# The front of a decoder layer: batch order of the first normalisation, logarithm and exponential in place of a power, and one load in two

**Profile.** One profiled execution on the slowest core, in us unless ns is written; L12 is line 12 of the kernel. 1 busy time (PEld: TensorE's weight loads), 2 busy tenths in 40 slices (PEclk: granted clock), 3 DMA queues, 4 the chain that ended last, 5 costly groups with the idle time before them and its releaser, 6 DMA issues.

```text
span 83.4 us, 1467 instructions; the slowest of 8 cores (82.9 to 83.4 us)
## 1 busy us (share of the span) xinstructions
PE 75.3 (90%) x530; PEld 55.4 (66%) x530; DVE 57.9 (69%) x161; ACT 34.6 (42%) x80; POOL 39.3 (47%) x63
## 2 busy tenths in 40 slices
PE   3989968999998999999999999986999969989970
PEld 3979835297463566675764447875998959976830
DVE  1196689579999989999989767056263545977530
ACT  6002536388577898755274404300110014372520
POOL 2033172198989849999999972220000020500300
PEclk9999999999999999999999999999999999999999
DMA  0979999999960000000000000000000000000001
GB/s 5 277 155 258 309 302 330 283 370 336 329 247 28 8 0 0 4 0 0 0 4 0 0 0 0 8 0 0 0 0 0 0 0 8 0 0 0 0 0 63
DMA packets 3319, 6.93 MB, mean 83 GB/s; under 512 B 496, under 2 KB 1520, under 8 KB 3184
## 3 DMA queue, kind: packets, MB, share of 16 engines
q1 hardware_dynamic: 3312, 6.84, 26.6%
HBM read 6.71 MB, written 0.13 MB: 82 GB/s over the span
## 4 chain that ended last, share of the span: by engine, by line
PE 50%; POOL 13%; DVE 11%; DMA 10%; SPq 7%; issue 4%; ACT 0%; DVEq 0%; ACTq 0%; POOLq 0%
DMA rows<-in_packed 10%; PE PS L365 9%; SPq L257 7%; PE PS L448 7%; PE PS L464 5%; POOL v_half L785 5%; PE PS L534 5%; PE PS L341 4%; PE PS L540 4%; PE PS L518 2%; PE PS L473 2%; PE PS L419 2%; PE PS L432 2%; POOL v_part L774 2%; POOL w_v L799 1%
## 5 line engine op out<-in xcount | busy, mean ns | idle before, releaser
L931 DVE SCALAR_TENSOR_TENSOR xc<-PS,small,xc 128x446 f32<-128x446 f32 (+2 forms) x30 | 19.1, 672 | 1.7 <-ACT xc L595 1.4
L341 PE MATMUL PS<-before_own 128*128 128x128 f32 x122 | 17.9, 299 | 1.7 <-DVE before_own L878 1.3
L341 PEld LDWEIGHTS PS<-before_own 128*128 128x128 f32 x122 | 16.8, 213 | 2.3 <-DVE before_own L878 1.3
L365 PE MATMUL PS<-hT,w_x 128*128 128x448 f32 x36 | 15.3, 547 | 0.0
L365 PEld LDWEIGHTS PS<-hT,w_x 128*128 128x128 f32 x36 | 6.3, 190 | 4.5 <-issue 4.0
L633 ACT ACTIVATE xc<-xc 128x448 f32<-128x448 f32 x10 | 5.6, 584 | 6.0 <-DVE xc L931 6.0
L595 ACT ACTIVATE xc<-PS,small 128x448 f32<-128x448 f32 x10 | 6.3, 630 | 2.8 <-PE PS L365 1.6
L762 POOL TENSOR_TENSOR rs<-ve,mhalf 128x2 f32<-128x2 f32 x4 | 3.0, 742 | 8.1 <-DVE ve L889 8.1
L838 POOL TENSOR_TENSOR src<-xsd,ex_slot 128x512 f32<-128x512 f32 x6 | 6.3, 1081 | 0.0
L884 DVE BATCH_NORM_STATS2 st<-x_all 128x6 f32<-128x256 f32 x8 | 3.0, 418 | 4.0 <-DMA x_all<-in_packed 3.8
L983 DVE TENSOR_TENSOR past_src<-PS,w_past 128x512 f32<-128x512 f32 x8 | 5.4, 681 | 0.3 <-PE PS L464 0.3
(11 more groups left out here) (167 smaller groups left out, 137.6 us busy)
## 6 DMA issues: line engine op xcount, KB each, us to landing
x_all<-in_packed SPq DMA_DIRECT2D x4, 256.0 KB, 4.9
experts_w<-in_packed SPq DMA_DIRECT2D x1, 1024.0 KB, 12.6
w_x<-in_packed SPq DMA_DIRECT2D x1, 640.0 KB, 8.5
w_z<-in_packed SPq DMA_DIRECT2D x1, 512.0 KB, 8.3
w_out_sb<-in_packed SPq DMA_DIRECT2D x1, 512.0 KB, 9.2
w_qk<-in_packed SPq DMA_DIRECT2D x1, 512.0 KB, 11.7
cb_m<-in_packed SPq DMA_DIRECT2D x1, 448.0 KB, 9.3
rows<-in_packed SPq DMA_DIRECT2D x1, 288.0 KB, 8.6
```

Source lines behind the costliest of these rows:

```text
L341: pe.matmul(PS[:, WARM_BANK, 0:P], before_own[:, :], before_own[:, :], start=True, stop=True)
L365: mm = pe.matmul(unit_psum(n), w_x[:, M_AT[m], kd, :], hT[:, kd, 2 * pair:2 * pair + 2, 0:PAST], start=(kd == 0), stop=(kd == KD - 1))
L931: dve.scalar_tensor_tensor(mine[:, :, tap:], unit_psum(n)[:, :, 0:PAST - tap], conv_w[:, m, HALO - tap:TAPS - tap], mine[:, :, tap:], ALU. ...
```

**Starting point.**

| what | value |
|---|---|
| median of three runs | 85.86 us |
| the profiled execution's own time | 85.26 us |
| its span (slowest core) | 83.4 us |
| spans of the 8 cores | 82.9 to 83.4 us |
| TensorE matmul busy | 75.3 us (90%) |
| VectorE busy | 57.9 us (69%) |
| ScalarE busy | 34.6 us (42%) |
| GpSimd busy | 39.3 us (47%) |

**Task.**

```python
x = x + ssm(layernorm(x), W_in, conv_w, dt_bias, A_log, D, norm_w, W_out)
x = x + experts(layernorm(x), token_ids, ctx, ctx, ctx)
x = x + routed_attention(layernorm(x), conv_w, Wq, Wk, Wv, Wg, router_w, Wout)

# layernorm: (x - mean) / sqrt(var + 1e-5)
# ssm: zxbcdt = x @ W_in.T; xBC = silu(causal_conv4(xBC)); dt = softplus(dt_raw + dt_bias)
#      scan over positions of B, C, dt, A = -exp(A_log); y = (Y + D*xs) * silu(z)
#      rms norm of y, then @ W_out.T
# routed_attention: the head sums of Wv and of Wv * (router difference) are needed
#      before v and the router logits can be projected from the third norm
```

**Patch.** Four things are done together. Batch 0 is normalised by VectorE before the statistics of batch 1 are taken. The reciprocal deviation is exp(-ln(var + eps)/2) on ScalarE in two instructions, instead of an addition on VectorE and a power on GpSimd. Units 0 and 1, for batches 0 and 1, are projected in four parts, one batch each, placed between the transposes; unit 1 was one piece after all transposes. The weight tile of unit 1 (128 KB) is taken out of the 640 KB load w_x and is a load of its own ahead of it. The numbers of warming matmuls go from 10, 6, 2, 2 to 11, 2, 2, 2, at other places.

```diff
@@ -52,7 +52,7 @@
 UNIT_BANKS = (6, 7, 2)
 
 
-WARM_START, WARM_GATE, WARM_NORM, WARM_MASK, WARM_ROUTE, WARM_VALUES, WARM_HEADS = (10, 6, 2, 2), (2, 1), 8, 2, 6, 4, (3, 3)
+WARM_START, WARM_GATE, WARM_NORM, WARM_MASK, WARM_ROUTE, WARM_VALUES, WARM_HEADS = (11, 2, 2, 2), (2, 1), 8, 2, 6, 4, (3, 3)
 
 
 PAIR_AT = [sum(B - d for d in range(lag)) for lag in range(B)]
@@ -60,7 +60,7 @@
 
 
 LOADS = (("x0", C * D), ("ident", P), ("x1", C * D), ("w_b", KD * P), ("x2", C * D), ("small", SMALL), ("x3", C * D),
-         ("w_x", (MX - 1) * KD * P), ("w_dt", KD * H), ("decay_masks", NDECAY * OWN), ("w_z", KD * HID), ("w_v", KD * DV),
+         ("w_x1", KD * P), ("w_x", (MX - 2) * KD * P), ("w_dt", KD * H), ("decay_masks", NDECAY * OWN), ("w_z", KD * HID), ("w_v", KD * DV),
          ("rows", H + 2 * DV), ("cb_masks", (NS + 1) * P), ("x_own", D), ("w_out", MZ * D), ("ctxT", E * KD * D),
          ("w_qk", KD * 4 * DK), ("w_g", KD * DV), ("heads", (KD + 1) * P), ("w_out3", KD * D))
 LOAD_AT = {name: (P * sum(w for _, w in LOADS[:i]), width) for i, (name, width) in enumerate(LOADS)}
@@ -172,6 +172,7 @@
         og = sb("og", KD, P)
 
         in_x = [sem(f"in_x{b}") for b in range(B)]
+        in_wx1, var_logs = sem("in_wx1"), sem("var_logs")
         before_own_set, hT_own_ready = sem("before_own_set"), sem("hT_own_ready")
         in_ident, in_dt, in_wb, in_wx, in_small, in_rows, in_decay, in_z, in_cbm, in_own, in_out, in_experts, in_w3, in_heads, in_last = sems(
             "in_ident in_dt in_wb in_wx in_small in_rows in_decay in_z in_cbm in_own in_out in_experts in_w3 in_heads in_last")
@@ -270,7 +271,8 @@
             load(flat(x_all[:, 2, :, :]), packed("x2"), in_x[2])
             load(small[:, :], packed("small"), in_small)
             load(flat(x_all[:, 3, :, :]), packed("x3"), in_x[3])
-            load(w_x[:, 1:, :, :].rearrange("p m k n -> p (m k n)"), packed("w_x"), in_wx)
+            load(flat(w_x[:, 1, :, :]), packed("w_x1"), in_wx1)
+            load(w_x[:, 2:, :, :].rearrange("p m k n -> p (m k n)"), packed("w_x"), in_wx)
             load(flat(w_dt[:, :, :]), packed("w_dt"), in_dt)
             load(flat(decay_m[:, :, :]), packed("decay_masks"), in_decay)
             load(flat(w_z[:, :, :]), packed("w_z"), in_z)
@@ -341,10 +343,17 @@
                     pe.matmul(PS[:, WARM_BANK, 0:P], before_own[:, :], before_own[:, :], start=True, stop=True)
 
             keep_warm(WARM_START[0])
-            pe.wait_ge(rstd_ready, 1)
-            keep_warm(WARM_START[1])
-            pe.wait_ge(var_ready, 2)
-            keep_warm(WARM_START[2])
+
+            def fill(n, b):
+
+                m, pair = UNITS[n]
+                pe.wait_ge(in_wx1 if n else in_wb, 16)
+                pe.wait_ge(hT_sb, b + 1)
+                for kd in range(KD):
+                    mm = pe.matmul(unit_psum(n)[:, b, :], w_x[:, M_AT[m], kd, :], hT[:, kd, b, 0:PAST],
+                                   start=(kd == 0), stop=(kd == KD - 1))
+                if b:
+                    mm.then_inc(past_ps, 1)
 
             def own_channels(group):
 
@@ -387,20 +396,17 @@
 
             pe.wait_ge(in_ident, 16)
             transpose_h(0)
+            keep_warm(WARM_START[1])
+            fill(0, 0)
+            keep_warm(WARM_START[2])
+            transpose_h(1)
             keep_warm(WARM_START[3])
-            transpose_h(1)
-
-            pe.wait_ge(in_wb, 16)
-            for b in range(2):
-                pe.wait_ge(hT_sb, b + 1)
-                for kd in range(KD):
-                    mm = pe.matmul(unit_psum(0)[:, b, :], w_x[:, M_AT[MB], kd, :], hT[:, kd, b, 0:PAST],
-                                   start=(kd == 0), stop=(kd == KD - 1))
-            mm.then_inc(past_ps, 1)
+            fill(0, 1)
+            fill(1, 0)
             transpose_h(2)
             transpose_h(3)
+            fill(1, 1)
             pe.wait_ge(in_wx, 16)
-            past_channels(1)
             step_sizes()
             own_channels(0)
             own_channels(1)
@@ -596,16 +602,32 @@
                                scale=conv_w[:, m, HALO:TAPS]).then_inc(past_taps[0], 1)
 
 
+            def deviation(b):
+
+                act.wait_ge(var_ready, b + 1)
+                act.activation(ve[:, b, :], mv[:, b, :, 1], ACT.Ln, bias=eps_col[:, :]).then_inc(var_logs, 1)
+                act.wait_ge(var_logs, b + 1)
+                act.activation(rs[:, b, :], ve[:, b, :], ACT.Exp, scale=-0.5).then_inc(rstd_ready, 1)
+
+            def hT_copy(b):
+                act.wait_ge(hT_ps, b + 1)
+                act.activation(hT[:, :, b, :], PS[:, b % 2, :].rearrange("p (k t) -> p k t", k=KD), ACT.Copy)\
+                   .then_inc(hT_sb, 1)
+
+            act.wait_ge(pool_const, 2)
+            deviation(0)
+            hT_copy(0)
+            deviation(1)
             act.wait_ge(shift_ready, 1)
             act.activation(x_all[:, 1, 0, :], x_all[:, 1, 0, :], ACT.Identity, scale=rs[:, 1, 0:1], bias=shift[:, :])\
                .then_inc(h_ready_act, 1)
-            for b in range(B):
-                if b == 2:
-                    act.wait_ge(in_small, 16)
-                    first_tap(0)
-                act.wait_ge(hT_ps, b + 1)
-                act.activation(hT[:, :, b, :], PS[:, b % 2, :].rearrange("p (k t) -> p k t", k=KD), ACT.Copy)\
-                   .then_inc(hT_sb, 1)
+            hT_copy(1)
+            deviation(2)
+            deviation(3)
+            act.wait_ge(in_small, 16)
+            first_tap(0)
+            hT_copy(2)
+            hT_copy(3)
 
             def own_first_tap(group):
                 act.wait_ge(own_ps, group + 1)
@@ -756,10 +778,6 @@
             pool.memset(one_col[:, :], 1.0).then_inc(pool_const, 1)
             pool.memset(dta_from[:, :, PAST:], 0.0).then_inc(pool_const, 1)
             pool.memset(w_heads[:, :, PAST:], 0.0).then_inc(pool_const, 1)
-            pool.wait_ge(pool_const, 2)
-            for b in range(B):
-                pool.wait_ge(var_ready, b + 1)
-                pool.tensor_tensor(rs[:, b, :], ve[:, b, :], mhalf[:, :], ALU.pow).then_inc(rstd_ready, 1)
             for b in range(B):
                 pool.wait_ge(hT_sb, b + 1)
                 pool.tensor_copy(hT_own[:, :, b * OWN:(b + 1) * OWN], hT[:, :, b, PAST:]).then_inc(hT_own_ready, 1)
@@ -883,10 +901,9 @@
                 for c in range(C):
                     dve.bn_stats(st[:, b, c, :], x_all[:, b, c, :]).then_inc(stats, 1)
                 for c in range(C):
-                    dve.wait_ge(stats, b * (2 * C) + c + 1)
-                    dve.bn_aggr(mv[:, b, c, :], st[:, b, c, :]).then_inc(stats, 1)
-                dve.wait_ge(stats, (b + 1) * (2 * C))
-                dve.tensor_scalar(ve[:, b, :], mv[:, b, :, 1], EPS, None, ALU.add).then_inc(var_ready, 1)
+                    dve.wait_ge(stats, b * C + c + 1)
+                    ins = dve.bn_aggr(mv[:, b, c, :], st[:, b, c, :])
+                ins.then_inc(var_ready, 1)
 
             def normalised(b, tiles=range(C)):
                 dve.wait_ge(rstd_ready, b + 1)
@@ -902,8 +919,8 @@
                    .then_inc(shift_ready, 1)
 
             token_stats(0)
+            normalised(0)
             token_stats(1)
-            normalised(0)
             shifted(1)
             normalised(1, (1,))
             token_stats(2)
@@ -1195,7 +1212,7 @@
         "w_out3": by_partition(np.asarray(L0_ffn_Wout)),
     }
     w_x = shared.pop("w_x").reshape(P, -1)
-    shared |= {"w_b": w_x[:, 0:KD * P], "w_x": w_x[:, KD * P:]} | constants
+    shared |= {"w_b": w_x[:, 0:KD * P], "w_x1": w_x[:, KD * P:2 * KD * P], "w_x": w_x[:, 2 * KD * P:]} | constants
     in_maps = []
     for core in range(NCORES):
         end = (core + 1) * OWN
```

**Outcome.** Faster: a run takes 0.87% less time than it did.

The changed kernel took 85.18 us (median of four runs, 85.04 to 85.25), the kernel before 85.93 us beside it (85.85 to 86.0). The ratio is 0.9913, with a 95% interval of 0.9884 to 0.9941: 0.87% faster. In all ratios and medians of this document executions are left out in which the cores of one die were disturbed by a lower clock.

What follows compares the result with a forecast made beforehand. TensorE's waits bound the kernel up to about 15 us, but the chain ending last ran through the rows load, GpSimd's w_heads and TensorE's transposes. Sum: 85.86 + 0.0 (front) + 0.2 (later rows), about 86.0 us, between 85.5 and 86.5.

Steps and rivals of the forecast that it cites:

- the gate: TensorE's transposes at 26.78 us wait for GpSimd's w_heads, done at 26.73; predicted to move with rows, 0.1 to 0.4 us later.
- The front becomes shorter, the step sizes begin 1 to 1.5 us earlier: Work up to the step sizes at 15.02 us: they and VectorE's and ScalarE's work begin 1 to 1.5 us earlier.
- TensorE waited only 0.3 us for w_heads, so the gain from the front is about zero: At TensorE's wait for w_heads: TensorE arrives a microsecond earlier but stands there, so the term is 0.0 us.
- rows lands 0.1 to 0.4 us later through the added load: Load queue, rows landing at 16.14 us: one more load ahead delays rows and the end; 0.2 us in the sum.
- The way to the other side: GpSimd beside VectorE, or the rows load: shorter operations or no later landing, ending at 85.5 us; faster by over 0.2%: 0.27.

Runs made afterwards that it cites:

- the norm's part: Kernel before plus only the change's statistics, ScalarE deviations and batch order; units and loads as before: 85.45 us, ratio 0.9964.
- the units' part: Kernel before plus only unit 1 projected batch by batch between the transposes, its weight tile loaded alone: 85.46 us, ratio 0.9970.

**Why the prediction was wrong.**

**The main cause.** The metric is the slowest of eight cores, and what held the slowest core in the kernel before was not w_heads but VectorE's two scans, stretched by GpSimd. In a second profile of the kernel before, which took 86.05 us, inside the range of its timed runs (85.51 to 86.14), seven of eight cores began the scans after GpSimd had started v_half, an addition of its head sum of w_v, and the scans took 1.61 to 1.89 us instead of 1.17. On the slowest cores unit 5's projection, which waits for VectorE, then began at 29.62 us. The change makes the front (x, norm, transposes, units, step sizes) shorter: the step sizes begin at 13.91 us in the mean of the eight cores instead of 14.62 and 14.91 us in the two profiles of before. The scans then come ahead of v_half and take 1.12 to 1.17 us on every core, and unit 5's projection begins at 28.86 us at the latest. From there to the end all cores of these three profiles take 54.4 to 54.6 us, so the 0.76 us between 29.62 and 28.86 accounts for the gain of 0.75 us. With the head sum moved behind the second norm in the kernel before, a core whose step sizes came just as late (15.32 us) had scans of 1.13 us and began unit 5's projection at 28.82 us. The timed runs fit: the slowest core's span has a median of 84.0 us over 49 executions of before and of 83.4 us over four of the changed kernel. That every one of the 49 had the stretch is argued from these spans, and no kernel was run that takes away the collision alone and leaves the gate. Each half of the change alone gave 0.3 to 0.4%, and neither had a stretched scan in its profile.

**"The front becomes shorter, the step sizes begin 1 to 1.5 us earlier": right in kind, the size at or below the lower end.** On the slowest core they began 1.1 us earlier, at 13.92 instead of 15.02 us; in the mean of the eight cores 0.7 us earlier than in the first profile of before and 1.0 us earlier than in the second. Both parts of the reason held when run alone: 4.45 us from the statistics of batch 3 to the step sizes with the norm's part on a core with a late batch 3, 4.34 us with the units' part, instead of 5.01.

**"TensorE waited only 0.3 us for w_heads, so the gain from the front is about zero": the step that failed.** It was read from the slowest core of one profiled execution, and is right for that: there the gate moved by 0.14 us and the span by 0.2 us. But that execution took 85.26 us, less than any of the 49 executions of the same kernel that were timed beside the experiments (85.31 us and more). The second profile, at 86.05 us, shows the gate open on six of eight cores, the slowest among them (no wait at the transposes of w_heads), and seven of eight scans stretched. The prediction weighed two chains, the front through TensorE and GpSimd's through w_heads, and set what GpSimd does to VectorE beside it at nothing in its sum. That third term was 0.72 us on the slowest cores, and it hung on the length of the front: a scan that began up to 4.83 us behind GpSimd's first operation on rows was not stretched, one that began 5.06 us behind was.

**"rows lands 0.1 to 0.4 us later through the added load": 0.11 us on the slowest core, nothing in the mean, and no cost.** On the slowest core rows landed at 16.25 instead of 16.14 us, but w_heads was done 0.13 us earlier. GpSimd's first operation on rows began at 16.05 us in the mean over the cores after, 16.01 and 16.03 us in the two profiles of before. The 0.2 us that the forecast added for it did not come. Without the added load, unit 1 waits for the whole weight load, and the kernel took 85.65 us.

**The way to the other side, "GpSimd's operations run shorter because VectorE's heavy work is at another place beside them, or rows lands no later", 85.5 us: the right place with the engines the other way round.** What the two engines do beside each other is the main cause, but it was VectorE's scan that had been stretched, not GpSimd's work. With the gate and the collision both removed from the kernel before, by moving GpSimd's centring of w_v behind the second norm, it took 85.66 us, 0.2 us less. That understates what they cost: in its new place the head sum stretched VectorE's normalisation from 0.41 to 0.80 us, and the part behind unit 5 became 0.4 to 0.5 us longer. The same move in the changed kernel gave 85.00 us. Both pay the same price, so the 0.6 to 0.7 us between them is the front alone, with the gate open: there the front does count by itself. How much of the rest is the gate and how much the scan was not separated by these two runs.

**What to carry to other kernels.**

When the profiled execution is faster than the timed ones, its chain of waits need not be the chain that sets the metric: here 0.6 us between 85.26 and 85.86 us was the whole question. Profile again until one execution is typical, and read the wait that ends last on every core, not only on the slowest. Where a load's landing varies by a microsecond, look for what it brings side by side: two engines that work in turn in one execution can collide in the next, and a change that seems only to move slack can take the collision away. A wait that grows from 0.3 to 1.2 us is then not simply lost time; it is the slack that keeps late loads out of the result. And when work is moved to test what it holds up, compare the stretch behind its new place as well, since the move can cost there what it gains here: 0.4 to 0.5 us in this case, which left a net of 0.2 us that by itself says little about what the gate and the collision had cost.

**What the runs showed of the hardware that was not expected.**

- Loads issued in the same order land differently from core to core and execution to execution. On the 32 cores of the four profiles with the norm's old order the load of batch 1 landed between 4.71 and 6.74 us and that of batch 3 between 8.46 and 10.12 us, and the first statistics of batch 3 began between 9.0 and 10.3 us. In the changed kernel with the head sum moved away batch 3 landed at 11.29 us on one core, the slowest of its profile.
- Two scans of 128 x 224 elements took 1.12 to 1.17 us, and 1.58 to 1.89 us when a GpSimd operation on SBUF had started just before them; in the other order GpSimd's v_half took 1.03 instead of 0.72 us. With GpSimd's head sum moved away, the scan took 1.13 to 1.14 us on the three cores where it began 5.07 to 5.18 us behind GpSimd's first operation on rows. The Trainium skill, page "SBUF — State Buffer", section "Who interferes with whom", says that a VectorE instruction with two inputs in SBUF contends with a GpSimd instruction that reads SBUF, and that the one issued first keeps the ports while the other waits. The scan reads one_col and dta_heads, both in SBUF, and this case's traces agree: on seven cores, five in the second profile of before and two in the kernel with w_x whole, a lead of 0.04 to 0.05 us was enough for GpSimd to keep its 0.72 us and for the scan to lose 0.72 us. Two more cores of the second profile of before agree only in part: v_half had started 0.04 us ahead and took 1.17 us, and the scan took 1.61 us, so both lost 0.45 us.
- The same shows at another place with another operation. With the head sum moved behind the second norm, GpSimd's v_half started 0.07 us ahead of VectorE's normalisation of 128 x 256 elements, which then took 0.80 us instead of 0.41, on 16 of 16 cores.
- So a front that is 0.3 us late (step sizes at 15.31 instead of 15.02 us) went with 0.7 us more of span (84.15 instead of 83.43 us, core 1 of the two profiles of before). The later start and the scan's 0.72 us put VectorE 1.01 us behind; 0.63 us of it reached unit 5's projection (29.62 instead of 28.99 us), where VectorE was in time in the first profile.
